# Second layer's routing: earlier counts, down results in halves of two banks, map products spread over two chunks

## What was changed

Five things are altered, all in the routing phase.

1. `xn` has room for four chunks (both `hidden` buffers), each with a store semaphore of its own; normalisation waits for nothing, and the first products into each `hidden` buffer wait for the stores out of it.
2. The two count matmuls stand behind the first slice of `up(1)`.
3. Each bank of `Y` holds two batches' results in its halves. A whole chunk's down fits; a pair of results waits for the adds of the pair one chunk back, and DVE waits for pairs.
4. POOL makes the `at_tile` marks; DVE makes only `at_place`.
5. The map products stand in `up(2)` (two pairs), `down(1)` (four pairs) and `up(3)` (two pairs), where they stood in `up(3)` and `down(2)`. The first three gathers stand ahead of POOL's last two products, the other three behind them.

```diff
-        xn = hidden[1][:, :, :].rearrange("p f (s n) -> p (f s n)", s=1).rearrange("p (t n d) -> p t n d", t=2, d=D)
+        xn = [h[:, :, :].rearrange("p f n -> p (f n)").rearrange("p (t n d) -> p t n d", t=2, d=D)[:, t, :, :]
+              for h in hidden for t in range(2)]
...
-            def gated(i):
-                for f in range(KFS):
+            def gated(i, first=0, end=KFS):
+                for f in range(first, end):
                     m = i * KFS + f
                     pool.wait_ge(us_sb, m + 1)
-                    if f == 0 and i == 1:
-                        for u in range(2):
-                            pool.wait_ge(stored[u], 16 * NT // 2)
-                        pool.wait_ge(xt_ps, NT)
+                    if f == 0 and i < 2:
+                        for t in (2 * i, 2 * i + 1):
+                            pool.wait_ge(stored[t], 16)
+                        pool.wait_ge(xt_ps, 2 * i + 2)
...
+            def mark_tile(b):
+                if b >= NMAP:
+                    pool.wait_ge(map_ps, b - NMAP + 1)
+                for k in range(TOPK):
+                    last = nc.gpsimd.tensor_scalar(at_tile[b % NMAP][:, k, :], tiles[:, :], tile_of[:, k, b:b + 1],
+                                                   value[:, k, b:b + 1], ALU.is_equal, ALU.mult)
+                last.then_inc(tile_sb, 1)
...
+            gated(0)
+            gated(1)
+            pool.wait_ge(parts_sb, 1)
+            mark_tile(0)
+            mark_tile(1)
+            gated(2, 0, 2)
+            mark_tile(2)
+            mark_tile(3)
+            gated(2, 2, KFS)
+            for b in range(4, B):
+                mark_tile(b)
+            gated(3, 0, 2)
+            pool.wait_ge(rows_sb, 1)
+            for t in range(3):
+                gather(t)
+            gated(3, 2, KFS)
+            for t in range(3, len(x_in)):
+                gather(t)
...
-                    if b >= 2:
-                        pe.wait_ge(y_sb, b - 1)
+                    if i > 0 and n % 2 == 0:
+                        pe.wait_ge(y_sb, (i - 1) * NB + n + 2)
                     for f in range(KFS):
-                        last = nc.tensor.matmul(Y[n % 2][:, 0:D], hidden[i % 2][:, f, n * S:(n + 1) * S], wd[:, f, :],
+                        last = nc.tensor.matmul(Y[n // 2][:, n % 2 * D:(n % 2 + 1) * D], hidden[i % 2][:, f, n * S:(n + 1) * S], wd[:, f, :],
...
             def find(b):
-                pe.wait_ge(map_sb, b + 1)
+                pe.wait_ge(place_sb, b + 1)
+                pe.wait_ge(tile_sb, b + 1)
...
+            up(1, count)
+            down(0)
+            up(2, name_experts)
+            down(1, lambda n: find_two(2 + n))
+            up(3, lambda f: find_two(6 + f) if f < 2 else None)
+            down(2)
             down(3)
...
             added(0)
+            dve.wait_ge(parts_sb, 1)
+            for b in range(NMAP):
+                mark_place(b)
+            dve.wait_ge(te_ps, 1)
+            nc.vector.tensor_copy(tile_expert[:, :], TE[0:1, 0:TILES])
+            for b in range(NMAP, 12):
+                mark_place(b)
+            added(1)
+            for b in range(12, B):
+                mark_place(b)
             dve.wait_ge(map_ps, B)
```

More of the change, by code:

```diff
@@ L1374, in gated, with gather @@
                                             ).then_inc(hid_sb, 1)
[L1376 to L1379, removed]
+            def mark_tile(b):
[5 more added lines that the diff above has]
+                last.then_inc(tile_sb, 1)
+            def gather(t):
                 nc.gpsimd.indirect_dma_start(
@@ L1392, in turn_over @@
                     for n in range(NB):
-                        last = nc.tensor.transpose(XK[t % 2][k][:, n * S:(n + 1) * S], xn[:, t % 2, n, k * 128:(k + 1) * 128],
+                        last = nc.tensor.transpose(XK[t % 2][k][:, n * S:(n + 1) * S], xn[t][:, n, k * 128:(k + 1) * 128],
                                                    r.ident[:, :])
@@ L1449, in _, with count @@
             up(0)
[L1450 to L1460, removed]
+            def count(f):
+                if f == 0:
+                    pe.wait_ge(made, 10)
+                    pe.wait_ge(mem_sb, 1)
+                    m = member[:, :, :].rearrange("p b e -> p (b e)")
+                    nc.tensor.matmul(BEFORE[:, :], earlier[:, :], m, start=True, stop=True)
+                    nc.tensor.matmul(TOTALS[:, :], ones[:, :], m, start=True, stop=True).then_inc(cnt_ps, 1)
             def find_two(n):
@@ L1464, in find_two, with name_experts @@
                     find(b)
-            up(3, find_two)
-            down(2, lambda n: find_two(KFS + n))
+            def name_experts(f):
+                if f == 0:
+                    pe.wait_ge(te_sb, 1)
+                    nc.tensor.matmul(TE[0:1, 0:128], te[:, :], r.ident[:, :], start=True, stop=True).then_inc(te_ps, 1)
+                if f >= 2:
+                    find_two(f - 2)
+            up(1, count)
[4 more added lines that the diff above has]
+            down(2)
             down(3)
@@ L1492, in along, with added, mark_place @@
                 return t.rearrange("p (b o) -> p b o", o=1).broadcast_to((128, B, n))
[L1494 to L1495 removed]
+            def added(i):
+                for n in range(NB):
                     b = i * NB + n
[L1497 to L1499 removed]
+                    if n % 2 == 0:
+                        dve.wait_ge(y_ps, b + 2)
+                    nc.vector.scalar_tensor_tensor(out=r.X[:, b, :], in0=Y[n // 2][:, n % 2 * D:(n % 2 + 1) * D],
+                                                   scalar=sig[:, b:b + 1], in1=r.X[:, b, :], op0=ALU.mult, op1=ALU.add
+                                                   ).then_inc(y_sb, 1)
+            def mark_place(b):
+                if b >= NMAP:
+                    dve.wait_ge(map_ps, b - NMAP + 1)
+                for k in range(TOPK):
+                    last = nc.vector.tensor_scalar(at_place[b % NMAP][:, k, :], places[:, :], place_of[:, k, b:b + 1], None,
+                                                   ALU.is_equal)
+                last.then_inc(place_sb, 1)
             for t in range(NT):
[L1502 to L1504 removed]
                 for n in range(NB):
                     b = t * NB + n
[L1507 removed]
+                    last = nc.vector.tensor_scalar(xn[t][:, n, :], r.X[:, b, :], r.mv[:, b, 0:1], r.rstd[:, b:b + 1],
                                                    ALU.subtract, ALU.mult)
@@ L1576, in _ @@
             nc.vector.tensor_copy(tile_of[:, :, :], parts[0][:, :, :])
-            ch.link(nc.vector.tensor_copy(place_of[:, :, :], parts[1][:, :, :]))
+            nc.vector.tensor_copy(place_of[:, :, :], parts[1][:, :, :]).then_inc(parts_sb, 1)
             added(0)
[L1579 to L1594, removed]
+            dve.wait_ge(parts_sb, 1)
[8 more added lines that the diff above has]
+                mark_place(b)
             dve.wait_ge(map_ps, B)
@@ L1600, in _ @@
             nc.vector.tensor_copy(tile_rows[:, :], clipped[:, :]).then_inc(rows_sb, 1)
-            added(2, 3)
+            added(2)
             added(3)
```

16 lines of the change are left out of this document (8 added, 8 removed).

## The program it belongs to

```python
logits = x @ router_w                       # x: 2048 tokens x 256, 32 experts
probs = softmax(logits)
topk_w, topk_idx = top_k(probs, 4)
topk_w = topk_w / sum(topk_w)
act = silu(g) * u                           # per expert, width 192
routed = einsum('te,teh->th', combine, eo)
sh = silu(x @ sh_gate) * (x @ sh_up) @ sh_down   # one shared expert, width 512
sh = sh * sigmoid(x @ sh_gate_w)
out = x_in + tanh(g_ffn[1]) * (routed + sh)
```

## Where the time went without the edit

| | us |
|---|---|
| runs | 1495.78, 1491.2, 1495.98 |
| the profiled execution, its own time | 1492.29 |
| its span, first to last instruction | 1490.6 |
| PE busy | 1290.0 (87%) |
| DVE, ACT, POOL busy | 749.2, 673.0, 649.1 |
| the routing phase, from the first normalisation to the next phase's first transpose | 1033.26 to 1178.34 |

### Profiler output for the unedited kernel

How to read it: one execution, slowest core, us unless ns; L and a number is a source line. 1 busy time by engine, 2 the same in 40 slices (tenths; PEclk the granted TensorE clock), 3 DMA queues, 4 the chain that set the end, 5 groups by cost and what they waited for, 6 DMA issues and landing times. The chain is left out here.

```text
span 1490.6 us, 24628 instructions
## 1 busy us (share of the span) xinstructions
PE 1290.0 (87%) x8472; PEld 995.4 (67%) x8472; DVE 749.2 (50%) x1642; ACT 673.0 (45%) x1507; POOL 649.1 (44%) x600
## 2 busy tenths in 40 slices
PE   2899862999999999999999199996969899999970
PEld 0555541888888888888888167775636666666640
DVE  2677635444444444455443256664565444444437
ACT  1677731545555455555453065563212155555530
POOL 3222104466666555566664222210112277777740
PEclk9999975999999999999999599997789999999995
DMA  5333343344444444445443465002000155555528
GB/s 156 43 58 58 54 131 130 76 105 106 104 104 106 102 99 99 99 99 103 117 88 36 119 193 190 23 2 71 30 1 1 56 162 159 161 159 162 147 72 282
DMA packets 173340, 151.33 MB, mean 102 GB/s; under 512 B 79414, under 2 KB 141884, under 8 KB 173249
## 3 DMA queue, kind: packets, MB, share of 16 engines
q1 hardware_dynamic: 137152, 93.52, 21.7%
q0 software_dynamic: 33792, 54.57, 18.2%
q10 hardware_dynamic: 2304, 2.10, 0.4%
HBM read 112.37 MB, written 41.94 MB: 104 GB/s over the span
## 5 line engine op out<-in xcount | busy, mean ns | idle before, releaser
L1084 POOL DMA_INDIRECT x_dram<-e_y,rows x128 | 218.4, 1706 | 198.7 <-ACT e_y L1188 174.0
L1117 PE MATMUL bank<-e_xg_hi,e_w_hi 128*128 128x512 f32 x512 | 158.4, 391 | 0.0
L1117 PE MATMUL bank<-e_xg_hi,e_w_lo 128*128 128x512 f32 x512 | 158.0, 390 | 0.0
L1076 POOL DMA_INDIRECT e_xtok<-xn_dram,rows x128 | 125.5, 981 | 74.5 <-issue 38.4
L1117 PE MATMUL bank<-e_xg_lo,e_w_hi 128*128 128x512 f32 x512 | 157.7, 389 | 0.0
L1178 ACT CAST e_hidden_hi<-e_hid 128x512 fp32r<-128x512 f32 x128 | 79.5, 621 | 160.1 <-DVE e_hid L1222 160.1
L1222 DVE TENSOR_TENSOR e_hid<-e_sg,bank 128x512 f32<-128x512 f32 x128 | 88.1, 688 | 125.0 <-PE bank L1117 91.0
L1683 PE MATMUL bank<-e_wt,e_xT 128*128 128x384 f32 x384 | 148.5, 510 | 0.7 <-ACT e_wt L1727 0.6
L1225 DVE TENSOR_TENSOR e_hidden_lo<-e_hid,e_hidden_hi 128x512 fp32r<-128x512 f32 x128 | 88.6, 692 | 88.0 <-ACT e_hidden_hi L1178 88.0
L1659 POOL DMA_INDIRECT ys_dram<-e_yt,tile_dest x96 | 97.0, 1011 | 54.5 <-issue 35.0
L1117 PEld LDWEIGHTS bank<-e_xg_hi,e_w_lo 128*128 128x128 f32 x512 | 96.4, 188 | 20.2
(11 more groups left out here) (264 smaller groups left out, 2547.2 us busy)
## 6 DMA issues: line engine op xcount, KB each, us to landing
e_w<-in_L_ffn_w SPq DMA_DIRECT2D x48, 512.0 KB, 5.0
e_wd<-in_L_down SPq DMA_DIRECT2D x96, 192.0 KB, 2.8
wgu<-in_L_gate_up SPq DMA_DIRECT2D x8, 1536.0 KB, 7.3
c_y<-ys_dram SPq DMA_DIRECT2D x16, 512.0 KB, 8.3
X<-in_x SPq DMA_DIRECT2D x1, 2048.0 KB
b_cT<-in_ctx_t SPq DMA_DIRECT2D x8, 256.0 KB, 6.1
v_dram<-b_vtok SPq DMA_DIRECT2D x16, 128.0 KB, 1.8
b_vs<-v_dram SPq DMA_DIRECT2D x16, 128.0 KB, 3.4
```

Source lines behind the costliest of these rows:

```text
L1076: nc.gpsimd.indirect_dma_start(out=xtok[q][:, :], out_offset=None, in_=xn_dram[:, :], in_offset=bass.IndirectOffsetOnAxis(ap=rows[:, e, q: ...
L1084: nc.gpsimd.indirect_dma_start(out=x_dram[:, :], out_offset=bass.IndirectOffsetOnAxis(ap=rows[:, e, q:q + 1], axis=0), in_=y[q][:, :], in_ ...
L1117: last = nc.tensor.matmul(bank[f % 2][:, :], w[:, k * F0 + f * 128:k * F0 + (f + 1) * 128], x[:, k, h * SLOTS:(h + 1) * SLOTS], start=(w, ...
```

## Measured

The edit saved 1.3% of the run time.

The changed kernel takes 1475.23 us (median of 4 runs, 1473.92 to 1476.9) against 1495.3 in the runs of before beside it: a ratio of 0.987, 95% interval 0.9851 to 0.9889. I had said 1483.3, with a range from 1477 to 1495. So the sign is right, and the gain, 19 to 20 us, is half as large again as the 12.5 of my sum; the range missed it by 2 us.

A forecast was written before the change was run, and what follows sets the result against it. PE, the busiest engine, was taken as bound by work at full clock and elsewhere held by waits on DVE; -16.9 + 6 + 1 - 2.6 = -12.5 on 1492.3 gave 1479.8, as a median 1483.3, range 1477 to 1495.

The forecast's parts named there:

- Normalisation without waits: Ahead of the third chunk's transposes: PE's 2.14 us hole goes, -2.1 us.
- Counts earlier, down in halves: `up(1)` to the end of `down(0)`: earlier counts and no wait in `down(0)`; -14.8, or -16.9 with normalisation's 2.1.
- Map products and their marks: `up(2)` and `down(1)`: POOL's marks at 0.58 us each make PE wait, +6, and +1 for the clock.
- Rival (B): Shared port: each POOL mark waits for a whole DVE mark, 0.19; 11.2 us of waits, sum -7.3, 1488.5; chance 0.25.
- The end: Phase's end: gathers finish before PE, so only the block change follows DVE's last add; -2.6 us, at worst 0.
- Signs of being wrong: POOL's mark over 0.7 us, PE's waits at the map products over 10 us, or clock at 0.5 in `down(1)`.
- (A): Marks on POOL: POOL is no limit, a batch takes 1.94 us, some 2 us of waits; -17.5, 1478.3; chance 0.12.
- (C): Marks on POOL at upper prices, 3.7 us per batch, wait 21.2, clock drop 4; +5.7, 1501.5; chance 0.08.
- (D): Another wait replaces the hole in `down(0)`, or the weights come late; saving 0 to 5 us; chance 0.05.

The follow-up runs named there:

- before: The kernel without the change, or its profiled execution; 1495.3 us in the runs beside the changed kernel.
- e1_norm_only: The kernel before the change with only edit 1 (room for four normalised chunks, no normalisation waits): 1480.03 us, ratio 0.9901.
- e2_norm_waits_back: The changed kernel with two slots for normalised chunks and the waits for the stores back: 1487.37 us, ratio 0.9951.
- e11_gathers_last: The changed kernel with the last three gathers held until PE's last matmul of the phase: 1479.45 us, ratio 0.9904.
- e8_pool_probe: The changed kernel with 18 extra tensor_scalar on POOL, six kinds, ahead of its first product: 1473.47 us in one run.
- after: The changed kernel with all five edits, or its profiled execution: 1475.23 us, ratio 0.987.
- e5_hole_filled: The kernel before the change, waits kept, with ten unread matmuls on PE ahead of the third chunk's transposes: 1486.22 us, ratio 0.9957.

## Review

### Why the prediction was wrong in size, point by point

- **Normalisation without waits: this step failed.** I charged the hole's 2.14 us and nothing else. Measured 12.0, by `e1_norm_only` and `e2_norm_waits_back` alike: 3.9 ahead of the third transposes (the wait for the store; PE showed 2.1 of it as idle time, because its logits at half clock filled the rest), 6.4 from there to the gate product and 1.7 in `up(0)`, both clock. I did charge the clock behind the large hole in `down(0)` and in the new waits, but never asked at what clock the stretch around the small hole ran. Its price stood in the rows that I did quote: the first gate product took 3.66 us where a free one takes 1.88.
- **Counts earlier, down in halves: right.** -15.0 against -14.8. Taking back either edit alone costs about 7 (6.9 and 6.7), but not by its share of the hole: without the early counts the hole does not come back at all, and the cost comes through POOL's later marks. The chain's length beside POOL's products was right too, 18.9 (1076.8 to 1095.6 in the forecast).
- **Map products and their marks: right mechanism, wrong price.** +11.0 against +7 (6 of waits and 1 of clock). The place and releaser are as forecast; the mark's price was not, 0.70 against 0.58. Of the 0.70, 0.67 is the mark alone, from start to start, where I had 0.53; what DVE adds is 0.03, where I had 0.05. Over the twelve batches that is 32.2 us and 1.6. Put into my own sum: fourth slice of `up(2)` to batch 4's first mark 2.6 (I had 2.1), twelve batches at 2.81, 1.1 behind them, less the 26.4 that PE needs anyway: 37.5 - 26.4 = 11.1. PE's clock at 1.2 GHz from 1111 to 1116 is no term beside it: POOL's marks set when PE goes on, and PE at half clock only waits less. By this sum the 1 us for the clock was no term of its own; no run takes it apart.
- **Rival (B)** had the size of this term (11.2) partly by luck. It said each POOL mark waits for a whole DVE mark, 0.19. Such holds happen: nine marks took 0.88 to 1.00, 0.19 or more over the quiet 0.684. But they are nine of 64, since DVE's marks stood in rows with long pauses between them; over all marks the mean is 0.725, 0.04 more. Most of the size is the mark's own price, which (B) had at 0.53 too. DVE's place marks were mostly not stretched to the length of POOL's, as I had said they would be: their median is 308 ns, the longest 1678, beside two products. The Trainium skill, SBUF — State Buffer, "Who interferes with whom", says whoever issues first takes the shared port for the whole instruction. The DVE rows agree, and so do POOL's nine long marks, each longer by about one place mark.
- **The Trainium skill's** GPSIMD Engine Reference, section 3.1, gives about 2.6 cycles per element, by its 1.2 GHz an estimate of 2.2 ns. For the two-input product the rows agree (2.15, from 724 and 1275 ns); for this two-step form the probe's 3.3 ns and its 0.37 us fixed part decide against it, as the forecast had assumed.
- **The end: right**, -2.9 against -2.6, and `e11_gathers_last` shows the cause.
- **Signs of being wrong**: two of the three came. The mark's mean of 0.725 is over my 0.7, and the clock stood at 0.5 in `down(1)`, from 1111 to 1116. PE's waits, 7.2, stayed under 10.
- **Rivals (A), (C), (D)**: no. (C)'s 3.7 us per batch never came up; the longest batch took 3.2. The low end of the range came from (A), which went only by POOL. The stretch of 13.5 us at half clock could have given back 6.7; a range that allowed for it would have begun near 1470.

### What to carry to other kernels

Before costing a small wait, read the granted clock of the stretch around it: here a wait of 2 us was worth 12, two thirds of them clock behind it, and filling it with matmuls nobody reads brought back 8.6. Take the price of an instruction that moves to another engine from a row with the same kinds of operands (constants or pointers) and two sizes, and move it only to an engine that then keeps pace: DVE made these marks beside its own without holding PE up, and on POOL they cost 11 us. When the new work stands in its list behind an instruction that waits for another engine, a delay of that engine is passed on whole.

### What the runs showed of the hardware that was not expected

- `tensor_scalar` on POOL, fp32, 128 partitions, with two operands by pointer, took 0.37 us fixed and 3.3 ns per element (`e8_pool_probe`: 48, 96 and 192 elements); at 96 elements 0.53 with two constants and 0.68 to 0.69 with two pointers.
- POOL and DVE held each other, in both directions: a POOL mark of 0.684 took 0.88 to 1.00 in nine cases beside rows of DVE's place marks, and DVE's place mark took up to 1.68 beside POOL's products, where the quickest took 0.27 (after).
- Behind a hole of 2.14 us (before, the clock low already ahead of it) and of 3.77 (`e2_norm_waits_back`, the clock high ahead of it) the granted clock stood at 1.2 GHz through 13 us of unbroken small matmuls. With no hole (after, `e1_norm_only`) and with one of 1.23 (`e5_hole_filled`) it stood at 2.4 there. In after it rose at 1041.5, behind transposes alone; behind the same transposes in before it did not.
- The next block began 2.33 to 2.35 us behind POOL's last gather where that came last (`e11_gathers_last`, before), and 0.3 us behind DVE's last add where that did (1161.78 to 1162.09 in after).
